# Row-tiled expert products and router weights spread by DMA in a convolution, attention and mixture-of-experts kernel

## The edit

- The tokens of both halves now lie as 128 rows by part: columns 0 to 1567 hold the high part and columns 1568 to 3135 the low part, rows 0 to 63 the first half of the image and rows 64 to 127 the second. A first-layer step multiplies 64 rows by a weight of 64 rows: high by high, low by high, high by low, for both halves in turn (`half(h)`). The product of low by low is left out. The same holds for the key products, and the key ranges take the high part alone.
- The weights that fold attention, the router and the identity are laid out as block diagonals of 128 columns (`m16`, `wr_both`, `tokid`).
- The router's weights are turned (two transposes), copied to SBUF, stored in DRAM, and loaded back by DMAs that repeat a row over 64 partitions: 16 loads of 64 x 4 x 392 float32 for each image into four slots. The selection matmuls are gone.
- Gelu is written in place in its PSUM bank, in four banks; hg has six buffers; the second layer runs two pairs behind.
- An image load is asked for one pass earlier, after the shifted taps. The loop is unrolled.

```diff
-def pipeline(eng, body):
-
-    for it in (-1, 0):
-        body(image(it + 1), image(it), image(it - 1))
-    with eng.Fori(0, B // 2 - 1) as r:
-        body(Img(r * 2 + 2, 0, r + 1), Img(r * 2 + 1, 1, r), Img(r * 2, 0, r))
-        body(Img(r * 2 + 3, 1, r + 1), Img(r * 2 + 2, 0, r + 1), Img(r * 2 + 1, 1, r))
-    for it in (B - 1, B):
+def pipeline(body):
+
+    for it in range(-1, B + 1):
         body(image(it + 1), image(it), image(it - 1))
...
-        pw = [pb, pc[1]]
-
-        pconv = [pb, pz[0], pz[1], pc[1]]
+        ph = [pz[0], pz[1], pb, pc[1]]
+
+        pconv = [pz[0], pz[1], pb, pc[1]]
...
+            def store_gates(a):
+
+                for slot in range(SLOTS):
+                    wait(sp, gates_loaded[slot], a.n * 64)
+
+                sp.wait_ge(gate_copied, a.n + 1)
+                sp.dma_start(gates_hbm.rearrange("e (p t) -> p e t", t=TL), gate_rows[:]).then_inc(gate_stored, 16)
+
+            def load_gates(m, ck, pair):
+
+                sp.wait_ge(gate_stored, (m.n + 1) * 16)
+
+                wait(sp, hg_ready, (m.n * NCK + ck - 2) * 2 * NP + 4 * pair + 4)
+                slot = ck % 2 * 2 + pair
+                for e in range(2):
+                    rows = gates_hbm[e].rearrange("(x k n) -> x k n", x=2 * NP, k=NCK)[4 * pair:4 * pair + 4, ck, :]
+                    sp.dma_start(gates[slot][e * C:(e + 1) * C, :, :], rows.unsqueeze(0).to_broadcast([C, 4, CK])
+                                 ).then_inc(gates_loaded[slot], 16)
+
+            def body(c, a, m, coming):
+                if m is not None:
+                    load_gates(m, 2, 0)
+                    load_gates(m, 2, 1)
...
+                    else:
+                        load_residual(c)
+                        pair_rows(c)
+                if m is not None:
+                    load_gates(m, 3, 0)
+                    load_gates(m, 3, 1)
+                if c is not None:
+                    shift_taps(c)
+                if coming is not None:
+                    load_image(coming)
+                if a is not None:
+                    store_gates(a)
+                    for ck in range(2):
+                        for pair in range(2):
+                            load_gates(a, ck, pair)
...
+            def copy_gates(a):
+
+                act.wait_ge(gate_t, a.n + 1)
+                wait(act, gate_stored, a.n * 16)
+                s.activation(gate_rows[:].rearrange("p e t -> p (e t)"), pt[1][:, 0:2 * TL], ACT.Copy,
+                             scale=1.0 / CS
+                             ).then_inc(gate_copied, 1)
...
-                    s.activation(hid[j % 2][:], pz[j % 2][:, 0:CK], ACT.Gelu,
+                    s.activation(ph[j % 4][:, 0:CK], ph[j % 4][:, 0:CK], ACT.Gelu,
                                  scale=1.0 / (TS * WS)).then_inc(h_act, 1)
...
+                step(v.tensor_tensor(gate_cols.rearrange("p e n t -> p t n e"), oh1[:].rearrange(split_e, e=2),
+                                     oh2[:].rearrange(split_e, e=2), ALU.add))
...
-
-                    dve.wait_ge(b_mm, n + 1)
-                    v.tensor_tensor(hg[j % 4][:], pw[j % 2][:, 0:CK], hid[j % 2][:], ALU.mult).then_inc(hg_ready, 1)
+                    slot = ck % 2 * 2 + j // 4
+                    if j % 4 == 0:
+
+                        dve.wait_ge(gates_loaded[slot], (m.n * 2 + ck // 2 + 1) * 32)
+                    v.tensor_tensor(hg[hg_of(m, ck, j)][:], ph[j % 4][:, 0:CK], gates[slot][:, j % 4, :], ALU.mult
+                                    ).then_inc(hg_ready, 1)
...
-                    mm(pt[i % 2][:, 0:CK], wk16[:, 0, :], split1[:, n * CK:(n + 1) * CK], start=True, stop=True
+                for h in range(2):
+                    mm(pt[h][:, 0:CK], wk16[half(h), 0, :], split1[half(h), ck * CK:(ck + 1) * CK], start=True, stop=True
                        ).then_inc(k_mm, 1)
...
+                def product(ck, q, h, part, w):
+                    o = part * HALF + ck * CK + q * TL
+                    return mm(pkeys[ck % 2 * 2 + h][0:TL, q * HID:(q + 1) * HID], split1[half(h), o:o + TL],
+                              wk16[half(h), w, :], start=(q == 0 and part == 0 and w == 0), stop=(w == 1),
+                              skip_group_check=True)
...
-                    for part in range(2):
-                        for h in range(2):
-                            o = h * HALF + ck * CK
-                            last = mm(pt[ck % 2][h * C:(h + 1) * C, 0:CK], m16[:, part, :], split1[:, o:o + CK],
-                                      start=(part == 0), stop=(part == 1))
+                    for n, (part, w) in enumerate(((0, 0), (1, 0), (0, 1))):
+                        o = part * HALF + ck * CK
+                        last = mm(pt[ck % 2][:, 0:CK], m16[:, w, :], split1[:, o:o + CK], start=(n == 0), stop=(n == 2))
                     last.then_inc(ao_mm, 1)
...
+            def turn_gates(a):
+
+
+                pe.wait_ge(r_chain, a.n * R_CHAIN + R_CHAIN - 2)
+                for e in range(2):
+                    last = nc.tensor.transpose(pt[1][:, e * TL:(e + 1) * TL],
+                                               gate_cols[:, e].rearrange("p n t -> p (n t)"), ident_sb[0:TL, 0:TL])
+                last.then_inc(gate_t, 1)
...
-                    for h in range(2):
-                        o = h * HALF + ck * CK
-                        mm(out_y[h][:, 0:CK], tokid[:], split2[m.par][:, o:o + CK], start=True, stop=False,
+                    for part in range(2):
+                        o = part * HALF + ck * CK
+                        mm(psum[ck % 2][:, 0:CK], tokid[:], split2[m.par][:, o:o + CK], start=(part == 0), stop=False,
                            skip_group_check=True)
...
-                for j in range(2 * NP):
-                    if j in between:
-                        between[j]()
-                    if m is None:
-                        continue
-                    p, h = j // 2, j % 2
-                    o = h * HALF + ck * CK
-                    if ck > 0 or j >= 2:
-
-                        pe.wait_ge(hg_ready, (m.n * NCK + ck) * 2 * NP + j - 1)
-                    for part in range(2):
-                        last = mm(pz[j % 2][:, 0:CK], w1_16[:, part, p, :], split2[m.par][:, o:o + CK],
-                                  start=(part == 0), stop=(part == 1))
-                    last.then_inc(h_mm, 1)
-                    if ck == 0 and j == 0:
-
-                        pe.wait_ge(ct_done, m.n + 1)
-                    for q in range(NQ):
-                        last = mm(pw[j % 2][:, q * TL:(q + 1) * TL], sel_sb[:, q, p, :],
-                                  combT[m.par][:, h, ck * TL:(ck + 1) * TL], start=True, stop=True)
-                    last.then_inc(b_mm, 1)
-                    if h == 1 and p > 0:
-                        second(m, ck, p - 1)
-                    elif h == 1 and before is not None:
-                        second(m, before, NP - 1)
+                for p in range(NP):
+                    if 2 * p in between:
+                        between[2 * p]()
+                    if m is not None:
+                        if ck > 0 or p >= 2:
+
+                            pe.wait_ge(hg_ready, ((m.n * NCK + ck) * NP + p - 1) * 2)
+                        for n, (part, w) in enumerate(((0, 0), (1, 0), (0, 1))):
+                            o = part * HALF + ck * CK
+                            for h in range(2):
+                                last = mm(ph[p % 2 * 2 + h][:, 0:CK], w1_16[half(h), w, p, :],
+                                          split2[m.par][half(h), o:o + CK], start=(n == 0), stop=(n == 2))
+                                if n == 2:
+                                    last.then_inc(h_mm, 1)
+                    if 2 * p + 1 in between:
+                        between[2 * p + 1]()
+                    if m is not None and p >= 2:
+                        second(m, ck, p - 2)
+                    elif m is not None and before is not None:
+                        second(m, before, p + 2)
...
-            pipeline(pe, body)
+            pipeline(body)
```

More of the change, by code:

```diff
@@ L152, in build @@
         all32 = sb("all32", [P, columns(PACK)])
-        all16 = sb("all16", [P, columns(PACK16)], F16)
+        ident16_sb = sb("ident16", [P, P], F16)
         aw_sb = conv_all[:, columns(CONV_PACK, "aw")]
@@ L222, in build @@
         nd16 = sb("nd16", [P, P], BF16)
-        expk = [sb(f"expk{i}", [TL, NQ, HID]) for i in range(3)]
+        expk = [xc[:, i * 2 * NQ:(i + 1) * 2 * NQ, :].rearrange("p t c -> p (t c)").rearrange("p (q k) -> p q k", q=NQ)
+                for i in range(4)]
         g_sb = sb("g_sb", [P, HID])
@@ L241, in build @@
         combT = [sb(f"combT{i}", [P, 2, CK], F16) for i in range(2)]
-        hid = [sb(f"hid{i}", [P, CK]) for i in range(2)]
-        hg = [sb(f"hg{i}", [P, CK]) for i in range(4)]
-        drop, drop_t, bias_row = hid[0][:, 0:P], hid[0][:, P:2 * P], hid[1][:, 0:P]
```

(75 more changed lines are left out.)

151 lines of the change are left out of this document (77 added, 74 removed).

## The computation

```python
def _L0_conv_ref(x, weight, A_w, se_w1, se_w2):
    w = weight * A_w
    a = jax.nn.sigmoid(conv3x3(jax.nn.relu(conv3x3(x, se_w1)), se_w2))
    return conv3x3(x, w) * a

def _L1_attn_ref(x, W_qkv, W_out, b_out):      # 4 heads of 32
    ...
    k = jax.nn.softmax(k, axis=2)              # over the 3136 tokens
    context = jnp.einsum('bhld,bhle->bhde', k, v)
    out = jnp.einsum('bhde,bhld->bhle', context, q)
    ...

def _moe(tokens, router_w, w1, b1, w2, b2):    # 8 experts of 64 x 64, top 2
    logits = tokens @ router_w.T
    probs = jax.nn.softmax(logits, axis=-1)
    rw, re = jax.lax.top_k(probs, TOP_K)
    rw = rw / jnp.maximum(rw.sum(-1, keepdims=True), 1e-12)
    combine = jnp.zeros((N, E)).at[jnp.arange(N)[:, None], re].set(rw)
    out = tokens
    for e in range(E):
        h = jax.nn.gelu(tokens @ w1[e] + b1[e], approximate=False)
        out = out + combine[:, e:e + 1] * (h @ w2[e] + b2[e])
    return out

x = x + _L0_conv_ref(_gn(x), ...)              # group norm of channel pairs
t = _to_tokens(x)
t = t + _L1_attn_ref(_ln_t(t), ...)
t = t + _L1_ffn_ref(_ln_t(t), ...)
```

## The kernel as it stood

| | |
|---|---|
| median of 3 runs | 800.37 us (800.19 to 800.56) |
| the profiled execution | 802.63 us, span 801.0 us |
| TensorE matmul busy | 664.7 us (83%), 7032 matmuls |
| VectorE busy | 502.2 us (63%) |
| ScalarE busy | 428.3 us (53%) |
| GpSimd busy | 242.7 us (30%) |
| mean granted TensorE clock | 0.938 |
| DMA moved | 36.70 MB |

### Profiler output for the unedited kernel

How to read it: one execution, slowest core, us unless ns; L and a number is a source line. 1 busy time by engine, 2 the same in 40 slices (tenths; PEclk the granted TensorE clock), 3 DMA queues, 4 the chain that set the end, 5 groups by cost and what they waited for, 6 DMA issues and landing times.

```text
span 801.0 us, 19055 instructions
## 1 busy us (share of the span) xinstructions
PE 664.7 (83%) x7032; PEld 410.7 (51%) x7032; DVE 502.2 (63%) x1178; ACT 428.3 (53%) x763; POOL 242.7 (30%) x382
## 2 busy tenths in 40 slices
PE   0666695899889987999889986999889988994695
PEld 0444463555546554656546554656546555653342
DVE  6655265766677575765777565865777566455653
ACT  1234454666466546576466546676456556654442
POOL 0142524243252225143342235152343134112000
PEclk9985898899999998899999999999989998996798
DMA  6350204020510131120510141120511100100011
GB/s 176 87 124 1 44 24 105 1 45 2 128 37 13 39 89 44 41 45 4 126 41 12 34 93 39 42 44 6 124 42 22 24 7 1 42 2 0 16 26 41
DMA packets 6532, 36.70 MB, mean 46 GB/s; under 512 B 1248, under 2 KB 1824, under 8 KB 5536
## 3 DMA queue, kind: packets, MB, share of 16 engines
q1 hardware_dynamic: 5152, 28.96, 16.2%
q0 software_dynamic: 1280, 6.42, 3.4%
HBM read 21.19 MB, written 6.42 MB: 34 GB/s over the span
## 4 chain that ended last, share of the span: by engine, by line
PE 52%; DVE 22%; issue 10%; ACT 9%; POOL 4%; DMA 1%; DVEq 0%; ACTq 0%; SPq 0%; POOLq 0%
PE pz L1306 10%; PE py L1286 5%; PE pc L1286 5%; PE pt L1161 4%; PE pc L1149 4%; DVE ss L835 3%; DVE hg L985 3%; PE pc L1313 2%; ACT xc L551 2%; PE pb L1313 2%; PE pt L1076 2%; PE pz L1212 2%; ACT sq L552 2%; PE pt L1252 2%; PE pt L1138 2%
## 5 line engine op out<-in xcount | busy, mean ns | idle before, releaser
L612 ACT ACTIVATE hid<-pz 128x392 f32<-128x392 f32 x256 | 126.1, 499 | 118.0 <-PE pz L1306 116.9
L1306 PE MATMUL pz<-split,w 128*128 128x392 f16 x512 | 135.2, 347 | 33.6 <-DVE hg L985 25.8
L462 POOL TENSOR_TENSOR split_tok<-xln,split_tok 98x512 f16<-98x512 f32 x64 | 78.0, 1244 | 142.0 <-ACT split_tok L561 142.0
L985 DVE TENSOR_TENSOR hg<-pb,hid 128x392 f32<-128x392 f32 x128 | 72.2, 564 | 55.4 <-ACT hid L612 52.4
L443 POOL TENSOR_TENSOR xp<-xf,xp 64x784 f16<-64x784 f32 x30 | 48.1, 1634 | 146.3 <-ACT xp L519 146.3
L985 DVE TENSOR_TENSOR hg<-pc,hid 128x392 f32<-128x392 f32 x128 | 72.2, 564 | 30.7 <-ACT hid L612 29.3
L1306 PEld LDWEIGHTS pz<-split,w 128*128 128x128 f16 x512 | 37.3, 102 | 87.5 <-DVE hg L985 57.1
L1286 PE MATMUL pc<-hg,all 128*64 128x392 f32 x256 | 58.7, 539 | 9.8 <-DVE hg L985 9.8
L455 POOL TENSOR_TENSOR res<-res,cg 128x392 f32<-128x392 f32 x32 | 31.6, 1018 | 109.7 <-DVE cg L925 109.7
L580 ACT ACTIVATE expk<-pt 98x512 f32<-98x512 f32 x64 | 37.4, 597 | 46.1 <-PE pt L1161 46.1
L840 DVE TENSOR_TENSOR xln<-xc,root 98x504 f32<-98x504 f32 x64 | 48.9, 798 | 20.9 <-POOL root L482 20.3
(11 more groups left out here) (213 smaller groups left out, 1242.8 us busy)
## 6 DMA issues: line engine op xcount, KB each, us to landing
xf<-in_x SPq DMA_DIRECT2D x14, 784.0 KB, 8.2
res<-in_x SPq DMA_DIRECT2D x16, 392.0 KB, 10.7
out_y<-t POOLq DMA_DIRECT2D x16, 392.0 KB, 4.6
xs<-xp SPq DMA_DIRECT2D x8, 420.5 KB, 3.9
xs<-xp SPq DMA_DIRECT2D x8, 413.2 KB, 5.7
zsh<-zt SPq DMA_DIRECT2D x72, 12.7 KB
all<-in_pack SPq DMA_DIRECT2D x1, 907.5 KB, 10.4
xf<-in_x SPq DMA_DIRECT2D x2, 448.0 KB, 6.4
```

The lines of the kernel that those rows point to most:

```text
L462: g.tensor_tensor(split_tok[:, t, C:P], xln[:, t, :], split_tok[:, t, 0:C], ALU.subtract).then_inc(done, 1)
L612: s.activation(hid[j % 2][:], pz[j % 2][:, 0:CK], ACT.Gelu, scale=1.0 / (TS * WS)).then_inc(h_act, 1)
L985: v.tensor_tensor(hg[j % 4][:], pw[j % 2][:, 0:CK], hid[j % 2][:], ALU.mult).then_inc(hg_ready, 1)
L1306: last = mm(pz[j % 2][:, 0:CK], w1_16[:, part, p, :], split2[m.par][:, o:o + CK], start=(part == 0), stop=(part == 1))
```

## On the chip

Change in run time: +0.63%.

The kernel after takes 804.64 us (median of 20 runs, 800.49 to 810.16), the kernel before in the same comparison 800.07 us (20 runs): a ratio of 1.0063, 95% interval 1.0044 to 1.0083. It is slower by 0.6%, where 723 us was forecast. Among the 20 runs the three shortest (800.49 to 801.62 us) had a mean granted clock of 0.899 to 0.901 and the three longest (809.71 to 810.16 us) one of 0.881 to 0.885.

What follows compares the result with a forecast made beforehand. TensorE was taken to set the pace in the four expert chunks of each image. Pairs 55, keys 16 and shorter last-chunk waits 16, less 10 us of added work, gave 77 us less: 723 us, 8 in 10 between 690 and 762.

Steps and rivals of the forecast that it cites:

- The half-height matmuls run side by side: Expert first layer on TensorE: two half-height tiles run at once, so it takes near 0.50 us instead of 0.77.
- The gain per pair: Four expert chunks: a pair costs 1.31 us, about 0.6 less; 77 us over 16 pairs and 8 images, counted as 55.
- The key products cheaper: Key stage: sixteen full steps become twelve per two chunks and ranges halve, perhaps 2 us an image, 16 us.
- The four banks and the deferred second layer: Last expert chunk: shorter waits, second layer two pairs behind, perhaps 2 us an image, another 16 us.
- What the change adds: Added transpose, copy, VectorE step and wider token products cost about 1.2 us an image, 10 us.
- The gate loads fit: Spread gates by DMA, 16 loads of 401 KB an image, expected to fit beside the image loads.
- The way to end slower that was named: Half-height matmuls run one after another and chunks wait for gates, 3 us an image: about 812 us; slower had chance 0.05.

## Looking back

### Why the prediction was wrong

**The half-height matmuls run side by side: right, but the pair was priced too low.** Two of them start at the same time in TensorE's timeline and the next step follows 0.17 us later; a pair of experts costs 1.45 to 1.48 us on the chain where it cost 1.92. The prediction had 1.31 us, with 0.50 us for a first layer that took 0.64 to 0.67 us, so a pair saves 0.44 to 0.47 us there and not 0.6. In the last image, where little else runs, sixteen pairs saved 4.9 us, 0.30 us each. The Trainium skill, TensorE: Matmul & The Clock Gate, section Why this matters for your kernels, states that matmuls of few rows in distinct row groups run concurrently; the trace agrees (both at 314.49 us).

**The gain per pair counted in all sixteen pairs of an image: wrong, and the largest error.** The prediction took 0.6 us times 16 pairs times 8 images, 77 us, and kept 55. Only in the second and third chunk did the eight pairs bring a gain beside other work: they take 14.5 us instead of 17.6, 3.0 us less an image. Between the traces of the old kernel with its loop written out and of the changed one, that is 18 us over seven images, and 4.9 us in the last: 23 us. The fourth chunk stays at 12.6 us and the first gets longer. When each first layer of the changed kernel was made longer by 0.49 us, the fourth chunk grew by 0.02 us, so TensorE's work is not what it waits for. The first chunk is different: with that added work it took 14.28 us at the full clock, against 12.85 us without it, so TensorE's work counts there, but the clock took the gain. For the fourth chunk the trace of before had shown it: TensorE stood idle there for the expert multiplications,

```profile
312.32 0.51 PE L1306 MATMUL pz<-split,w 128*128 128x392 f16 x2 [0.98 <-DVE hg L985]
...
315.38 1.58 PE L1286 MATMUL pc<-hg,all 128*64 128x392 f32 x4 [1.57 <-DVE hg L985]
```

while VectorE, ScalarE and GpSimd worked through the layer norm. A pair read in the one place where TensorE is full does not stand for the others.

**The clock: left out of the sum, and it cost more than anything else that was added.** With TensorE's work gone the stretch at the end of the fourth chunk has it busy for 2.2 of 4 us (3.0 and 2.7 with the old work), the granted clock falls to 1.2 GHz, and the first chunk, in which finishing, turning and first-layer matmuls are on the path, takes 15.9 us instead of the 12.6 us that the old work takes without a loop. With 24 matmuls added to an image whose results nobody reads, the clock stayed up there, the first chunk took 12.85 us and the kernel 794.3 us instead of 804.6. The Trainium skill, TensorE: Matmul & The Clock Gate, section What's actually happening, says that the clock is gated by how busy the array has been; the run with added work agrees.

**The key products cheaper, so the keys faster by 2 us: wrong.** The stage between the first and second expert chunk got longer, 13.9 us against 12.5. It is paced by one series on VectorE: key maximum, its copy, 3.8 us of statistics, the group norm's short steps, 1.9 us of scaling. TensorE's part of it is only two small matmuls for which VectorE waits, and the change put work in front of both: a whole second layer and the second chunk's products before the one (VectorE waits 2.10 us for it instead of 0.87 us), a second key chunk before the other (1.41 us instead of 0.90). The copy of the maximum also holds ScalarE's table load back by its 1.28 us. With that order put nearer to the old one and no work removed, the stage took 11.6 us and the kernel 784.9 us. The Trainium skill, ScalarE: Activation LUTs, section What ACT_TABLE_LOAD costs, gives 1283 ns for the load and about 1380 ns of drain beside it; the trace shows the 1.28 us and the next activation 0.02 us after it, so here the drain does not come on top.

**The four banks and the deferred second layer save 2 us in the last chunk: wrong.** It takes 12.6 us in both orders of work once the loop is left out of account. By the trace the layer norm's series on VectorE and GpSimd sets it; no run made that series shorter.

**What the change adds, 1.2 us an image: somewhat too high.** The stage of norm, convolution and router takes 31.9 us instead of 31.25, 0.7 us more; the new step that sums the gates takes 0.6 us on VectorE.

**The gate loads fit: right.** VectorE waits for them 4.1 us in all. With 49 of 51 MB of them left out, but as many packets, the kernel took 806.3 us, no less.

**The loop: not in the sum.** The change also wrote the loop out. That alone takes the old kernel from 799.87 to 791.35 us. So the change without it is about 13 us slower, not 4.6.

**The way to end slower that was named did not happen.** It needed half-height matmuls that run one after another and chunks that wait 3 us an image for their gates, for 812 us. The time came near that figure by luck: the matmuls run side by side and the waits for gates are 4.1 us in all. The prediction named neither the clock nor the order of the work around the keys.

**Main cause of the outcome.** The change made the kernel slower because TensorE's saved time brings a gain only in the second and third expert chunk, 3.0 us an image, and the change gives back 3.3 us in the first chunk, nearly all of it clock, 1.35 us around the keys by the order of the work, and 0.7 us of new work. Both causes undone together, by matmuls that keep the clock up and by the order around the keys, bring the kernel to 762.0 us, 4.9% below the old one (0.9469 to 0.9558) and 42.6 us below the change as made; that is 29.3 us below the old kernel without its loop. The order around the keys was changed in three things at once (the place of the matmul that carries the key maximum, the copy of the maximum, the place of the group norm's average), and which matters most was not run apart. Why the clock falls in some images during the key stage and not in others (15.5 against 13.9 us) is open.

### What to carry to other kernels

Before counting a cheaper step for every place where it stands, look in each stage for the engine that the others wait for; a run that makes the step dearer shows it, if the granted clock is read beside it. Where TensorE is freed beside a series on another engine, check its granted clock in the stretch behind, and put small matmuls that such a series waits for ahead of the large ones. Time the removal of a loop by itself, as it can hide part of what the rest costs (here 8.5 of 13 us).

### What the runs showed of the hardware that was not expected

- Work added to TensorE made the kernel faster: 24 matmuls of 392 columns an image, 804.6 to 794.3 us; added to the kernel with the other order around the keys, 784.9 to 762.0 us.
- Keeping the clock up in one stage can let it fall in another: with the gaps of the fourth chunk filled, three of five images ran the second and third chunk in 17.0 us instead of 14.5, until the key stage was shortened too.
- A loop of three repeats over a large body cost 8.5 us of 800: in its trace TensorE waits 2.13 and 2.78 us for nothing that the profile shows in two of five steady images, and without the loop in none of the five.
- 49 of 51 MB of broadcast loads beside the work cost no time that could be measured: without them, but with the same 43,500 packets, the kernel took 806.3 us instead of 804.6.
